# Local scores in three pieces in layer 0, and stacked fp32r parts for layer 2's head-norm roots

## The edit

In layer 0, query tile i (i from 1 to 3) no longer scores all keys of tiles 0 to i. It scores its own 128 keys, the 64 before them, and every 64th key before those: 193, 195 or 197 columns, in three products per head. The probabilities are turned in two blocks. The values of the 65 to 69 other keys are made by an additional group of products per batch (`near_values`) and lie together in a tile of their own. The mask is cut to the same columns. In layer 2 the inverse roots are written as fp32r by a ScalarE copy (`high`), a VectorE operation (`part`) makes the rows of the remainder beside the rows of the rounded part, and one fp32r product spreads both; the matrix for it is copied to fp32r once (`matrix`).

```diff
@@ -400,7 +400,8 @@
             for key in needs:
                 for due in after(*key):
                     e.wait_ge(*due)
-            mm = e.matmul(bank[:, columns], lhsT, rhs, start=start, stop=stop)
+            out = bank[:, columns] if isinstance(columns, slice) else bank[columns]
+            mm = e.matmul(out, lhsT, rhs, start=start, stop=stop)
         mm.then_inc(k.done["pe"], 1)
...
@@ -491,17 +492,19 @@
-    def __init__(s, name, z, ready):
-        s.name, s.z, s.ready = name, z, ready
+    def __init__(s, name, z, ready, loaded):
+        s.name, s.z, s.ready, s.loaded = name, z, ready, loaded
     def among(s, proj, b):
         square = lambda w, c: [("act", "square", (w, c))]
         total = lambda w: [("pe", "sum", w), ("dve", "guard", w)]
-        roots = lambda w: [("act", "log", w), ("act", "inverse", w)]
+        roots = lambda w: [("act", "log", w), ("act", "inverse", w), ("act", "high", w), ("dve", "part", w)]
         spread = lambda w, c: [("pe", "spread", (w, c)), ("dve", "scale", (w, c))]
         q, kk, v = range(C), range(C, 2 * C), range(2 * C, 3 * C)
-        order = [(q[0], []), (q[1], square(0, 0)), (q[2], square(0, 1)), (q[3], square(0, 2)), (kk[0], square(0, 3)),
+        matrix = [] if b else [("dve", "matrix", 0)]
+        order = [(q[0], matrix), (q[1], square(0, 0)), (q[2], square(0, 1)), (q[3], square(0, 2)), (kk[0], square(0, 3)),
                  (None, total(0)), (kk[1], roots(0)), (kk[2], square(1, 0)), (None, spread(0, 0) + square(1, 1)),
                  (kk[3], square(1, 2)), (None, spread(0, 1)), (v[0], square(1, 3)), (None, total(1)),
...
@@ -520,13 +523,15 @@
                 for due in after(s.name, b, "square", (i, c)):
                     e.wait_ge(*due)
             for c in range(C):
-                mm = e.matmul(bank[32 * c:32 * c + 32, :], k.strip[:, i, :], k.t1[:, c, :], start=True, stop=True)
+                mm = e.matmul(bank[32 * c:32 * c + 32, :], k.strip[:], k.t1[:, c, :], start=True, stop=True)
         else:
             w, c = i
-            for due in after(s.name, b, "inverse", w):
+            for due in after(s.name, b, "part", w):
+                e.wait_ge(*due)
+            for due in after(s.name, 0, "matrix", 0):
                 e.wait_ge(*due)
             rows = slice(32 * c, 32 * c + 32)
-            mm = e.matmul(bank, k.spread[rows, w, :], k.rstd[rows, :], start=True, stop=True)
+            mm = e.matmul(bank, k.spread[rows, :], k.rootparts[rows, 1, :], start=True, stop=True)
         mm.then_inc(k.done["pe"], 1)
     def act(s, k, e, b, kind, i, after):
...
@@ -543,6 +548,10 @@
             for due in after(s.name, b, "guard", i):
                 e.wait_ge(*due)
             ins = e.activation(k.sd, k.sd, ACT.Ln)
+        elif kind == "high":
+            for due in after(s.name, b, "inverse", i):
+                e.wait_ge(*due)
+            ins = e.activation(k.rootparts[:, 0, :], k.rstd, ACT.Copy)
         else:
             for due in after(s.name, b, "log", i):
...
@@ -559,9 +568,19 @@
             for due in after(s.name, b, "sum", i):
                 e.wait_ge(*due)
             if i:
-                for due in after(s.name, b, "inverse", 0):
+                for due in after(s.name, b, "part", 0):
                     e.wait_ge(*due)
             ins = e.tensor_scalar(k.sd, s.tab.at[(s.name, b, "sum", i)], 1e-24, None, ALU.max)
+        elif kind == "matrix":
+            e.wait_ge(*s.loaded)
+            ins = e.tensor_copy(k.spread[:], k.spread_read[:])
+        elif kind == "part":
+            for due in after(s.name, b, "high", i):
+                e.wait_ge(*due)
+            for due in after(s.name, 0, "matrix", 0):
+                e.wait_ge(*due)
+            ins = e.scalar_tensor_tensor(out=k.rootparts[:, 1, :], in0=k.rootparts[:, 0, :].bitcast(F32),
+                                         scalar=k.lesser[:], in1=k.rstd, op0=ALU.mult, op1=ALU.add)
         else:
             w, c = i
             for due in after(s.name, b, "spread", i):
...
@@ -682,6 +701,14 @@
     def width(s, u):
         return P * s.tiles_of(s.units[u][2])
+    def score_ops(s, b, quad):
+        return [(s, b, "pe", "scores", u) for u in quad]
+    def scored(s, u):
+        return "scores"
     def column(s, c, i, hl):
...
@@ -828,6 +855,90 @@
         ins.then_inc(k.done["act"], 1)
+class NearHeads(Heads):
+    def __init__(s, *args, near, **more):
+        s.near = near
+        super().__init__(*args, **more)
+    def score_ops(s, b, quad):
+        kinds = ("scores", "before", "far") if s.units[quad[0]][2] else ("scores",)
+        return [(s, b, "pe", kind, u) for kind in kinds for u in quad]
+    def scored(s, u):
+        return "far" if s.units[u][2] else "scores"
+    def width(s, u):
+        i = s.units[u][2]
+        return 3 * P // 2 + 2 * i - 1 if i else P
+    def pe(s, k, e, b, kind, u, after):
+        if kind == "scores":
+            c, _, i, hl = s.units[u]
+            bank = s.tab.claim(e, s, b, kind, u, after)
+            for due in after(*s.q_ready(b, c)):
+                e.wait_ge(*due)
+            for due in after(*s.k_ready(b, c)):
+                e.wait_ge(*due)
+            if u == 0:
+                e.wait_ge(*s.k_loaded(b))
+            rows = slice(hl * s.dv, (hl + 1) * s.dv)
+            q, kk = s.q(b, c)[rows, i * P:(i + 1) * P], s.k(b, c)
+            mm = e.matmul(bank[:, 0:P], q, kk[rows, i * P:(i + 1) * P], start=True, stop=True)
+        elif kind == "before":
+            c, _, i, hl = s.units[u]
+            rows, bank, kk = slice(hl * s.dv, (hl + 1) * s.dv), s.tab.at[(s.name, b, "scores", u)], s.k(b, c)
+            mm = e.matmul(bank[:, P:P + 64], s.q(b, c)[rows, i * P:(i + 1) * P], kk[rows, i * P - 64:i * P],
+                          start=True, stop=True)
+        elif kind == "far":
+            c, _, i, hl = s.units[u]
+            rows, bank, kk = slice(hl * s.dv, (hl + 1) * s.dv), s.tab.at[(s.name, b, "scores", u)], s.k(b, c)
+            mm = e.matmul(bank[:, P + 64:s.width(u)], s.q(b, c)[rows, i * P:(i + 1) * P],
+                          kk[rows, 0:128 * i - 127:64], start=True, stop=True)
+        elif kind == "turn":
+            for due in after(s.name, b, "exp", u):
+                e.wait_ge(*due)
+            bank = s.tab.claim(e, s, b, kind, u, after)
+            prob = k.Pr[:, (s.first[b] + u) % 6, :]
+            mm = e.transpose(bank[:, 0:P], prob[:, 0:P], k.ident[:])
+            if s.units[u][2]:
+                mm = e.transpose(bank[0:s.width(u) - P, P:2 * P], prob[:, P:s.width(u)], k.ident[:])
+        elif kind == "values":
+            c, ip = divmod(u, 2)
+            n = s.tab.group_number[(s.name, b, u)]
+            for due in after(s.name, b, "copy", (u + 1) * s.G - 2):
+                e.wait_ge(*due)
+            for due in after(s.name, b, "copy", (u + 1) * s.G - 1):
+                e.wait_ge(*due)
+            for due in after(*s.v_ready(b)):
+                e.wait_ge(*due)
+            bank = s.tab.claim(e, s, b, kind, u, after)
+            for half in range(2):
+                i = 2 * ip + half
+                queries, others = slice(half * P, (half + 1) * P), 64 + 2 * i - 1
+                for hl in range(s.per):
+                    mm = e.matmul(bank[hl * s.dv:(hl + 1) * s.dv, i * P:(i + 1) * P], s.v(b, i, s.vhead(c, hl)),
+                                  s.PT[:, n % 2, hl, 0, queries], start=True, stop=i == 0)
+                for hl in range(s.per) if i else ():
+                    mm = e.matmul(bank[hl * s.dv:(hl + 1) * s.dv, i * P:(i + 1) * P],
+                                  s.near(b, i, s.vhead(c, hl))[0:others, :], s.PT[0:others, n % 2, hl, 1, queries],
+                                  start=False, stop=True)
+        else:
+            super().pe(k, e, b, kind, u, after)
+            return
+        mm.then_inc(k.done["pe"], 1)
+    def turned(s, k, b, u):
+        _, ip, i, hl = s.units[u]
+        n = s.tab.group_number[(s.name, b, s.group(u))]
+        half, kinds = i - 2 * ip, 2 if i else 1
+        return (s.PT[:, n % 2, hl, 0:kinds, half * P:(half + 1) * P],
+                s.tab.at[(s.name, b, "turn", u)][:, 0:kinds * P].rearrange("p (j q) -> p j q", q=P))
 def seated(k, tab, segments):
...
@@ -925,8 +1038,8 @@
     spreads = []
     for t in range(-1, len(quads) + 2):
         m = quads[t + 1][0] if t + 1 < len(quads) else len(mains)
-        for h, b, u in units(t + 1):
-            seq.append((h, b, "pe", "scores", u))
+        for h, b, u in units(t + 1)[0:1]:
+            seq.extend(h.score_ops(b, range(u, u + 4)))
         turn(t, 0)
         turn(t, 1)
...
@@ -1195,13 +1308,16 @@
         x = sb("x", [P, C, B, T])
         with ExitStack() as scope:
             hNlow = scope.enter_context(nc.sbuf_tensor("sb_hNlow", [P, C, T], F32R))
+            scope.enter_context(nc.sbuf_tensor("sb_t1_offset", [P, C, T], F32))
+            k.rootparts = scope.enter_context(nc.sbuf_tensor("sb_rootparts", [P, 2, T], F32R))
```

(78 more changed lines are left out.)

## The computation

```python
# layer 0: 16 query heads of 32, 4 key/value heads, latent of 128
h = layernorm(x) * (1 + scale) + shift
q = h @ Wq.T;  c_kv = h @ Wkd.T;  k = c_kv @ Wku.T;  v = c_kv @ Wvu.T
q, k = rope(q), rope(k)
blk = idx // 128
mask = (|key - query| > 64) & ~(key % 64 == 0)  |  (blk[key] > blk[query])
attn = softmax(where(mask, -inf, q @ k.T / sqrt(32)))
x = x + (attn @ v) @ Wo.T
# layer 1: 8 query heads of 64, one key/value head, no mask, then a gated MLP
...
# layer 2: 16 heads of 32; every head vector of q and k is divided by its norm
qn = q / max(norm(q), 1e-12) * sm;  kn = k / max(norm(k), 1e-12)
attn = softmax(qn @ kn.T + attn_bias);  x = x + ((attn @ v) @ Wproj.T + bproj) * gamma1
# then an MLP; layer 3: experts, norm, output projection
...
```

## Baseline

| what | number |
|---|---|
| time, median of 3 (lowest to highest) | 2440.07 us (2438.58 to 2442.01) |
| profiled execution: its time, its span | 2440.45 us, 2438.7 us |
| TensorE busy in the span | 2292.4 us (94%), 13314 instructions |
| VectorE, ScalarE, GpSimd busy | 1210.7, 1071.2, 294.2 us |
| chain that ended last | PE 83%, DVE 7%, ACT 6% |
| line 705 (scores), 95 to 475 us: busy for 32x128, 32x256, 32x384, 32x512 | 10.7 us x120, 11.8 us x120, 13.9 us x120, 19.2 us x128 |
| line 729 (values), 95 to 475 us: busy for width 256, 128 | 34.3 us x488, 12.4 us x248 |
| line 815 (exponential), mean of one | 635 ns |

### One profiled run, no edit

How to read it: one execution, slowest core, us unless ns; L and a number is a source line. 1 busy time by engine, 2 the same in 40 slices (tenths; PEclk the granted TensorE clock), 3 DMA queues, 4 the chain that set the end, 5 groups by cost and what they waited for, 6 DMA issues and landing times.

```text
span 2438.7 us, 33137 instructions
## 1 busy us (share of the span) xinstructions
PE 2292.4 (94%) x13314; PEld 1510.6 (62%) x13314; DVE 1210.7 (50%) x2486; ACT 1071.2 (44%) x2417; POOL 294.2 (12%) x246
## 2 busy tenths in 40 slices
PE   6879999999999999999999989999998989999998
PEld 2445455455555687888877756565664568888633
DVE  2465564554457444433433355657477655444332
ACT  2465565544445221111113266656567652222473
POOL 3332121121021011000001010101010110000021
PEclk9899999999999999999999989999999999999999
DMA  9111011000010002110102211111110001000001
GB/s 334 58 39 34 6 48 35 23 20 20 22 40 26 31 26 74 56 65 26 35 7 78 78 51 54 42 47 44 61 36 19 27 26 35 21 15 1 1 18 52
DMA packets 59594, 105.60 MB, mean 43 GB/s; under 512 B 10576, under 2 KB 24160, under 8 KB 59440
## 3 DMA queue, kind: packets, MB, share of 16 engines
q1 hardware_dynamic: 58480, 101.02, 12.5%
q0 software_dynamic: 960, 2.45, 0.3%
HBM read 77.76 MB, written 10.49 MB: 36 GB/s over the span
## 4 chain that ended last, share of the span: by engine, by line
PE 83%; DVE 7%; ACT 6%; POOL 1%; issue 1%; SPq 1%; DMA 1%; POOLq 0%; DVEq 0%; ACTq 0%
PE banks L1100 35%; PE banks L403 21%; PE banks L713 8%; PE banks L705 6%; PE banks L729 5%; DVE sb_Pr L785 2%; ACT sb_Pr L815 2%; PE banks L265 1%; PE banks L739 1%; PE banks L529 1%; PE banks L611 1%; ACT sb_PT L820 1%; DVE sb_hN L364 1%; PE banks L619 1%; SPq L1753 1%
## 5 line engine op out<-in xcount | busy, mean ns | idle before, releaser
L1100 PE MATMUL banks<-sb_HH,sb_Ws 128*128 128x512 f32 x1536 | 492.1, 394 | 12.7 <-DVE sb_HL L990 7.3
L713 PEld LDWEIGHTS banks<-sb_ident,sb_Pr 128*128 128x128 f32 x2176 | 240.7, 142 | 208.3 <-issue 69.7
L713 PE MATMUL banks<-sb_ident,sb_Pr 128*128 128x128 f32 x2176 | 317.5, 283 | 40.5 <-DVE sb_PT L792 13.1
L1100 PEld LDWEIGHTS banks<-sb_HH,sb_Ws 128*128 128x128 f32 x1536 | 291.0, 189 | 77.8 <-issue 17.2
L815 ACT ACTIVATE sb_Pr<-sb_Pr,sb_nmax 128x512 f32<-128x512 f32 (+3 forms) x512 | 321.7, 635 | 28.2 <-DVE sb_nmax L785 28.2
L1100 PE MATMUL banks<-sb_hidH,sb_Ws 128*128 128x512 f32 x1024 | 331.0, 392 | 0.0
L785 DVE CUSTOM_DVE_ANT_0 sb_Pr<-banks,sb_bias 128x512 f32<-128x512 f32 (+3 forms) x512 | 273.2, 586 | 87.0 <-PE banks L705 83.4
L1100 PE MATMUL banks<-sb_HL,sb_Ws 128*128 128x512 f32 x768 | 301.0, 392 | 0.0
L820 ACT ACTIVATE sb_PT<-banks 128x512 f32<-128x512 f32 (+3 forms) x320 | 154.4, 528 | 303.0 <-PE banks L713 302.5
L792 DVE COPY sb_PT<-banks 128x512 f32<-128x512 f32 (+3 forms) x320 | 181.1, 603 | 179.4 <-PE banks L713 178.4
L705 PE MATMUL banks<-sb_R 32*128 32x512 f32 (+4 forms) x1280 | 212.0, 584 | 13.7 <-DMA sb_R<-sb_R 6.7
(11 more groups left out here) (141 smaller groups left out, 2795.6 us busy)
## 6 DMA issues: line engine op xcount, KB each, us to landing
sb_ring<-split_units SPq DMA_DIRECT2D x48, 512.0 KB, 3.3
sb_ropet<-sb_R SPq DMA_DIRECT2D x70, 128.0 KB, 2.0
sb_staged<-in_L_cond_Wfc SPq DMA_DIRECT2D x16, 512.0 KB, 4.4
sb_wada<-in_L_cond_Wada SPq DMA_DIRECT2D x6, 1024.0 KB, 6.2
split_units<-sb_unitpair SPq DMA_DIRECT2D x12, 512.0 KB, 2.9
sb_x<-in_x SPq DMA_DIRECT2D x4, 1024.0 KB, 9.8
sb_staged<-in_L_cond_Wg SPq DMA_DIRECT2D x8, 512.0 KB, 3.5
sb_staged<-in_L_cond_Wu SPq DMA_DIRECT2D x8, 512.0 KB, 4.5
```

The lines of the kernel that those rows point to most:

```text
L713: mm = e.transpose(bank[:, j * P:(j + 1) * P], k.Pr[:, n % 6, j * P:(j + 1) * P], k.ident[:])
L1100: mm = e.matmul(bank, lhsT, rhs, start=i == 0, stop=i == len(mats) - 1)
```

## Measured

New time over old: 0.9833, so faster.

The changed kernel takes 2398.35 us (median of four, 2397.19 to 2402.75) against 2441.04 us of the kernel before on the same chip: a ratio of 0.9833, 95% interval 0.982 to 0.9846, 42.7 us less. The forecast was 2405 us, in a range of 2380 to 2430.

A forecast was written before the change was run, and what follows sets the result against it. The prediction took TensorE to bound the kernel in both changed places; layer 0's terms gave -15 us and layer 2's -20 us, so 2440 - 35 = 2405 us, range 2380 to 2430.

The forecast's parts named there:

- The rival: a shorter softmax: Layer 0's attention: VectorE and ScalarE have slack, so sparing them counts only where TensorE waits; no chance given.
- Narrow scores: Layer 0, later query tiles: 24 narrow score instructions per quad take about 1.3 us against 0.97 on average, +16 us.
- Values: Layer 0: 56 value pieces of width 128 replace 46 mixed ones, 0.05 against 0.063 us each, -2 us.
- Transposes: Layer 0: transposes fall from ten to seven per head and four query tiles, 192 in all, -28 us.
- The additional product: Layer 0: the extra value product is 12 instructions of 0.14 us per batch, +6 us.
- Less waiting: Layer 0: TensorE waits less for the softmax and its copies, with 22.3 us idle before the transposes, -7 us.
- Layer 2: Root spreads as 32 single fp32r products, -24 us; copy and VectorE operation lengthen the chain, +4; together -20 us.

## Review

### Why the prediction was right, and which of its terms were not

**The main cause.** TensorE sets the time in both attentions, and the change takes work from it in both. In layer 0's attention (from its first softmax maximum on VectorE to layer 1's first) its busy time fell from 336.1 us to 309.9 us and the stage from 374.0 us to 346.5 us. In layer 2's (first to last maximum) it fell from 473.4 us to 455.2 us and the stage from 508.6 us to 492.7 us. The lead, the stretch before layer 0's first maximum, took 7.7 us back, the other stages gave 6.2 us. With layer 0's part alone (the short scores, with their mask, transposes and values) the kernel took 2414.5 us against 2440.3 us; with layer 2's part alone (the fp32r spreads of the inverse roots) 2430.1 us against 2438.8 us, and 14 to 17 us less where runs of like mean granted clock are compared; with both 2398.4 us against 2441.0 us. So the two parts add up. The difference isn't one of clock: the profiled runs of before and after both had a mean of 0.98. That TensorE's removed work would be what counts was the forecast's mechanism, and it held; the total of 2405 us was met partly because the misses of its terms cancelled.

**The rival: a shorter softmax.** In layer 0's attention VectorE's busy time fell too, from 220.1 us to 174.2 us, and ScalarE's from 234.7 us to 192.9 us. No run shortened the softmax alone. But if it had set the time, work given back to TensorE would have been free, and it was not: 192 transposes put back lengthened the stage by 9.8 us, and TensorE was busy for 90% of the stage before and for 89% after.

**Narrow scores: sign wrong.** The forecast added 16 us, as each quad of the later tiles gets 24 narrow instructions for 8 wide ones. It took 0.04 to 0.05 us as their floor and 1.3 us for the 24, which is more than 24 times the floor (1.0 to 1.2 us). Busy time fell by 7.1 us (61.2 to 54.1). With the scores made full width again, and all else as changed, they took 58.2 us and the kernel 2404.3 us; at like granted clock that is 3 to 4 us more than the changed kernel, where the forecast's term would have made it 16 us less. The trace shows where the estimate broke. Scores of one quad (four heads) on TensorE after, 24 instructions:

```profile
151.91 0.50 PE L890 MATMUL banks<-sb_R 32*128 32x128 f32 x8
152.23 0.35 PE L894 MATMUL banks<-sb_R 32*128 32x64 f32 x8
152.40 0.35 PE L899 MATMUL banks<-sb_R 32*128 32x5 f32 x8
152.69 0.33 PE L906 MATMUL banks<-sb_ident,sb_Pr 128*128 128x128 f32 x1
```

and before, 8 instructions, 512 wide:

```profile
147.53 1.14 PE L705 MATMUL banks<-sb_R 32*128 32x512 f32 x8
148.60 0.88 PE L713 MATMUL banks<-sb_ident,sb_Pr 128*128 128x128 f32 x6
```

After, the eight 128 wide start 0.32 us ahead of the eight 64 wide, these 0.17 us ahead of the eight 5 wide, and the transposes follow 0.29 us later: 0.78 us in all. Before, the next work starts after 1.07 us. A narrow instruction more costs 0.02 to 0.04 us. The 0.05 us was a group's busy time divided by its count, with the end of the last instruction in it; that quotient is more than what one costs. On this the Trainium skill ("TensorE: Matmul & The Clock Gate", Step-by-step: what each phase is for) states that a matmul's drain is hidden by the next one's stream, and an isolated one can't hide it; the starts above agree.

**Values: too small.** The products of probabilities and values were forecast at -2 us and measured at -9.5 us of busy time (41.1 to 31.6), for the same reason (no run put these alone back): 128-wide pieces were priced at 0.05 us each, and 864 of them ran in 31.6 us, 0.037 us each. The term also took 46 pieces a quad and batch before, from the 736 that a window showed; there are 48 (768), by which it would have been some 2 us larger.

**Transposes: too large.** The 192 transposes less were forecast at -28 us, 0.145 us each. Busy time fell by 20.1 us, 0.105 us each: the 0.16 us of before was again a busy time over a count, with the ends of short groups in it. When 192 transposes were put back, the stage grew by 9.8 us and the kernel by 12 us (2410.4 us), though they were busy for 19.4 us. Some 6 us of it went into gaps where TensorE had waited anyway (idle 36.6 us, then 30.5 us). The rest, 3.5 us, is about what the clock gave back, a mean of 0.95 in that stage against 0.94: length times one less the granted clock, summed over windows of 10 us, is 16.4 us there against 19.6 us.

**The additional product: nearly right.** The values of the 65 to 69 other keys, made once per batch, were forecast at +6 us for four batches, 1.5 us each. In the stage, for three of them, TensorE's time on the value products of the latent rose from 3.3 us (24 instructions) to 9.5 us (60), 2.1 us each:

```profile
L404 PE MATMUL banks<-sb_W,sb_t 128*128 128x128 f32 (+4 forms) x60 | 9.5, 281 | 0.4 <-ACT sb_R L1480 0.4
```

**Less waiting: wrong.** The forecast took 7 us off for less waiting for the softmax and its copies; TensorE's idle time in the stage was 37.9 us and is 36.6 us. The softmax became shorter, but so did the TensorE work beside it.

**The lead and the clock: not in the sum.** The lead went from 86.6 us to 94.3 us, and layer 0's attention ran at a mean granted clock of 0.94 against 0.97. Length times one less the granted clock, summed over windows of 10 us, is 19.6 us in that stage against 12.3 us, so up to some 7 us of its gain went back there (an estimate, as if TensorE were busy throughout). The stages behind gave as much: over the whole kernel the sums are 48.0 us and 47.5 us. The lead's 7.7 us could not be pinned on a part of the change. With the additional product put into the key product's step, so that the lead's steps stand in their old order, the first maximum came at 95.9 us, and with layer 2's part alone, which leaves the lead as it was, at 92.5 us. From 40 us to 50 us TensorE was busy throughout both in the kernel before and in that one; it was granted 1.00 in the first and 0.50 in the second. When the first scores no longer waited for the DMA copies that spread the keys over the strips, a stop of TensorE of 7.0 us became one of 3.9 us, the clock fell to 0.50 all the same, and the kernel took 2397.2 us, no difference that the intervals show. The clock drops at stops: from 80 us to 90 us of the kernel before, TensorE was busy for 3.8 us and was granted 0.52. The Trainium skill ("TensorE: Matmul & The Clock Gate", What's actually happening) says that the throttled state is the default and activity releases it. The rows at stops agree with that; the row of the first 10 us of the kernel before, in which TensorE does nothing and 1.00 is shown, does not. Why the clock is lower in one run than in another stays open.

**Layer 2: nearly right.** The forecast was -24 us for the spreads and +4 us for the longer chain of roots. The spreads' busy time fell by 20.5 us (36.6 to 16.1): one fp32r product takes 0.50 us and stands alone, where 0.36 us was taken from a stream of projection products. The longer chain is not seen before the spreads, where TensorE is idle for 4.1 us against 3.9 us; its idle time in all of layer 2's attention rose by 2.3 us (35.2 to 37.5), so the 4 us was too much rather than wrong in sign. The stage fell by 15.9 us, and at like granted clock layer 2's part alone is worth 14 to 17 us against the 20 us forecast.

### What to carry to other kernels

Price an instruction that will stand in a stream by the distance between starts, not by a group's busy time over its count: small groups carry the end of their last matmul, which made narrow values and transposes look about a third to a half dearer than they were. When TensorE work is taken out of a stage that already has idle time, expect only part of it back (10 us in the stage, 12 us of the kernel, for 19.4 us of transposes). Where runs of one kernel differ by 8 to 10 us, compare those of like granted clock before a part of a change is judged: full-width scores cost 6 us by the medians and 3 to 4 us at like clock. A stage that was not changed moved by 5 us with its clock (layer 2's attention, 508.6 us and 503.7 us), so a difference of that size in one stage says little alone.

### What the runs showed of the hardware

- A run's time moves with its mean granted clock: 2436 us at 0.983 and 2445 us at 0.979 for the same kernel, and 0.004 x 2440 = 9.8 us. The 10 us from 40 us to 50 us were granted 1.00 in one run (kernel before) and 0.50 in another (old order of the lead) while TensorE was busy throughout.
- After a stop the clock stays low into busy work: 3.2 us busy of 10 at 0.54, then 9.5 us of 10 at 0.61. Cutting the stop from 7.0 us to 3.9 us moved the low stretch some 5 us ahead and did not shorten it: the mean from 155 us to 180 us was 0.66 in both.
- In fp32 on 32-row strips, the next group starts 0.17 us after the start of eight instructions 64 wide, and 0.29 us after that of eight 5 wide, with the switch to transposes in it: nothing shows 5 columns to be cheaper than 64. The Trainium skill's "TensorEngine Tiling (Array Packing)", section Instruction Overhead, says that a matmul one column wide takes as long as one 60 wide; these starts don't contradict it.
